# The attention mask put into PSUM in quarters of TensorE's array

### What is the reference?

```python
def local_attention(q, k, v):              # b, h, n, d; w = 32; nw = n // w
    bq = q.reshape(b, h, nw, w, d)
    bk2, bv2 = look(bk), look(bv)          # the window before joined to each window
    mask = (it < jb) | (it > jb + w) | (jb == -1)
    sim = jnp.einsum('bhwie,bhwje->bhwij', bq, bk2) * QK_SCALE
    sim = jnp.where(mask, -jnp.finfo(sim.dtype).max, sim)
    attn = jax.nn.softmax(sim, -1)
    out = jnp.einsum('bhwij,bhwje->bhwie', attn, bv2)
    return out.reshape(b, h, n, d)
```

### What was edited?

The mask was two products of the whole array (128x128, 384 columns), one for each bank. Now a product of a single column comes first, with the wait ahead of it; then four products on the quarters, each with a 64x64 block of the identity and 64 rows of the mask. The mask's table is changed so that both halves of its rows hold the same pattern, and the start's variant is chosen by `s` and the block `c`.

```diff
 def band_masks():
-    i, j = np.arange(P)[:, None], np.arange(KB)[None, :]
-    seen = (j >= i % QB) & (j <= i % QB + WINDOW)
-    start = seen & ((i >= QB) | (j >= WINDOW))
+    i, j = np.arange(P)[:, None] % QB, np.arange(KB)[None, :]
+    seen = (j >= i) & (j <= i + WINDOW)
+    start = seen & (j >= WINDOW)
...
-                    for r in range(2):
-                        mul(bS[:, r * 512:r * 512 + 4 * KB], idb[:], mk[:, 1 if s else 0], start=True, stop=False,
-                            skip_group_check=True)
+
+                    mul(bS[:, 0:1], idb[:], idb[:, 0:1], start=True, stop=True, skip_group_check=True)
+                    for c in range(2):
+                        for r in range(2):
+                            rows = slice(r * DH, (r + 1) * DH)
+                            mul(bS[c * QB:(c + 1) * QB, r * 512:r * 512 + 4 * KB], idb[rows, r * DH:(r + 1) * DH],
+                                mk[rows, 1 if s or c else 0], start=True, stop=False, tile_position=(r * DH, c * QB),
+                                skip_group_check=True)
```

### Where does the old version spend its time?

One profiled execution on the slowest core, in us unless ns is written; L12 is line 12 of the kernel. 1 busy time (PEld: TensorE's weight loads), 2 busy tenths in 40 slices (PEclk: granted clock), 3 DMA queues, 4 the chain that ended last, 5 costly groups with the idle time before them and its releaser, 6 DMA issues. The chain is left out here.

```text
span 5920.3 us, 137436 instructions
## 1 busy us (share of the span) xinstructions
PE 5030.9 (85%) x44320; PEld 3349.6 (57%) x44320; DVE 4286.4 (72%) x8929; ACT 3878.1 (66%) x12978; POOL 3164.2 (53%) x3668
## 2 busy tenths in 40 slices
PE   7997799999999999999999999999999655777765
PEld 5776455555555555555555555555555314666654
DVE  4443788777888777878877888778887336888864
ACT  6663566666666666666666666666666347999960
POOL 0000666656665666566666666566656105898860
PEclk8887899999999999999999999999999767777776
DMA  0000211121112211122111211122111110000002
GB/s 16 14 14 32 65 46 48 48 62 49 48 48 54 57 46 48 46 61 55 48 48 46 64 48 48 47 57 55 48 46 46 39 53 8 0 0 0 0 12 89
DMA packets 215676, 245.78 MB, mean 42 GB/s; under 512 B 18281, under 2 KB 195570, under 8 KB 214002
## 3 DMA queue, kind: packets, MB, share of 16 engines
q1 hardware_dynamic: 215026, 237.48, 14.5%
HBM read 38.22 MB, written 16.78 MB: 9 GB/s over the span
## 5 line engine op out<-in xcount | busy, mean ns | idle before, releaser
L829 POOL TENSOR_TENSOR rot<-mm 128x512 f32<-128x512 f32 x768 | 1081.6, 1418 | 699.5 <-DVE mm L601 699.5
L705 ACT ACTIVATE Pm<-bS,nm 128x96 f32<-128x96 f32 x3072 | 994.9, 340 | 2.4 <-DVE nm L567 1.8
L823 POOL TENSOR_TENSOR rot<-rot,ir 128x1024 f32<-128x1024 f32 x384 | 791.2, 2082 | 19.0 <-POOL ir L147 7.4
L754 ACT ACTIVATE qT<-bM 128x512 f32<-128x512 f32 x384 | 229.3, 597 | 711.0 <-PE bM L464 711.0
L417 PEld LDWEIGHTS bO<-PT,Vb 96*64 96x64 f32 x12288 | 420.4, 137 | 481.9 <-ACT PT L719 344.5
L705 ACT ACTIVATION_READ_ACCUMULATOR Pm<-bS,nm 128x1 f32 x3072 | 635.1, 207 | 0.0
L1117 ACT ACTIVATE n_dA<-ssm_dt,n_A 128x64 f32 (+1 forms) x2048 | 613.6, 374 | 0.2 <-DVE n_A L1223 0.2
L417 PE MATMUL bO<-PT,Vb 96*64 96x64 f32 x12288 | 526.5, 228 | 86.5 <-ACT PT L719 83.3
L738 ACT ACTIVATE sq<-bA 128x512 f32<-128x512 f32 x384 | 228.7, 595 | 559.2 <-PE bA L429 559.2
L464 PE MATMUL bM<-idn,rot 128*128 128x128 f32 x3072 | 491.4, 283 | 115.8 <-ACT qT L754 48.3
L1076 PE MATMUL n_bS<-ssm_bc,n_idn 128*128 (+1 forms) x2112 | 368.4, 348 | 228.8 <-ACT n_Bs L1129 204.1
(11 more groups left out here) (244 smaller groups left out, 11082.5 us busy)
## 6 DMA issues: line engine op xcount, KB each, us to landing
Vb<-Vn SPq DMA_DIRECT2D x192, 384.0 KB, 4.1
Vb<-Vn SPq DMA_DIRECT2D x192, 256.0 KB, 3.9
Vb<-Vn SPq DMA_DIRECT2D x192, 96.0 KB, 3.9
Wqk<-f_wqk SPq DMA_DIRECT2D x6, 1024.0 KB, 5.7
xq<-xT SPq DMA_DIRECT2D x48, 128.0 KB, 2.6
xw<-xT SPq DMA_DIRECT2D x48, 128.0 KB, 3.2
xf<-xT SPq DMA_DIRECT2D x48, 128.0 KB, 2.3
xq<-xT SPq DMA_DIRECT2D x48, 127.8 KB, 2.7
```

Source lines behind the costliest of these rows:

```text
L705: w = f(Pm[:, n % 2, i], bS[:, half * 512 + k * KB:half * 512 + (k + 1) * KB], ACT.Exp, bias=nm[:, n % 2, i:i + 1], scale=1.0, accum_out=s ...
L823: tt(a, a, inv.unsqueeze(3).broadcast_to([P, T4, HG, DH]), ALU.mult).then_inc(s_kn, 1)
L829: tt(rot[:, par, j], mm[:, j % 2, 0], mm[:, j % 2, 1], ALU.add).then_inc(s_rope, 1)
```

### How fast was the old version?

| what | value |
|---|---|
| median of 3 runs | 5923.22 us (5916.66 to 5923.33) |
| profiled execution, its time and its span | 5922.3 us, 5920.3 us |
| busy over the span: TensorE, VectorE, ScalarE, GpSimd | 85%, 72%, 66%, 53% |
| score products, first and last start | 629.5 us, 4629.5 us |
| from 2,000 to 3,000 us: TensorE, VectorE, ScalarE, GpSimd busy | 919.16, 800.90, 670.57, 605.41 us |
| granted TensorE clock there | 1.00 |

### What was predicted before the run?

The prediction took TensorE, in a ring with ScalarE, to bound the local layers. Saving 0.14 us in each of 384 score steps gives 54 us, of which 80%, 43 us, counts: 5,880 us, range 5,850 to 5,918.

### Faster or slower?

The kernel needs nearly the same time, 0.45% less.

The changed kernel takes 5896.62 us (median of 15 runs, 5889.42 to 5916.68), beside 5923.22 us for the kernel before on the same chip: 26.6 us less, ratio 0.9955 (95% interval 0.9945 to 0.9964). The profiled execution's span fell from 5920.3 us to 5891.8 us.

A forecast was written before the change was run, and what follows sets the result against it.

The forecast's parts named there:

- the quarters overlap: In the mask on TensorE: four quarter products stream at once in 0.17 us, after about 0.10 us for column and change.
- The feared serial quarters: In the mask: bf16 quarters do not overlap, 0.68 us, the step loses 0.36 us, about 6,060 us; slower given 0.08.
- the saving in a step: From the mask's start to the first score product: 0.28 us in place of 0.42, 0.14 us less per step.
- some is lost; I count 80%: Where transposes wait for normalised probabilities or values by DMA, part of the 54 us is lost; 80% leaves 43 us.
- the two terms: The score steps' saving, 0.14 us times 384, 54 us, and the share of it that counts, 80%, giving 43 us.

### Why was the prediction right in direction and too high in size?

**The main cause.** The mask in quarters frees 0.197 us of TensorE in each of 384 score steps, and, taken together, only three steps of eight pass it on, because in the other five GpSimd's and ScalarE's work decides when TensorE may go on: 3 x 0.197 x 48 iterations = 28 us, and 26.6 us were measured (5923.22 to 5896.62 us). The two agree no closer than to a few us, since the jump back of TensorE's loop also differs (0.82 and 0.65 us of mean idle time, 21 times, 3.6 us). A first product of 472 columns, which takes back 0.2 us, left the time as fast as the change (25.8 us less than before) when it stood in steps 2 to 6, and left no gain (ratio 1.0013) when it stood in steps 0, 1 and 7. With three quarters of GpSimd's scaling left out, the same change brought 67.7 us (5850.72 to 5783.00 us). That GpSimd's chain holds steps 2 to 5 is shown by this; that ScalarE holds step 6 is read from the traces alone, as no run shortened its gelu.

**Right: the quarters overlap.** The forecast was 0.10 us for the single column and the change to quarters, then four streams at once. Measured: 0.11 us, and four quarters of 347 ns through in 0.36 us. The Trainium skill, "TensorE: Matmul & The Clock Gate", "Measured speedup vs the span model", gives packed products one duration plus about 4 ns for each further tile; the trace agrees (347 + 3 x 4 = 359 ns). The feared serial quarters, at 6,060 us, did not come.

**Too low: the saving in a step.** The forecast counted 0.14 us, up to the first score (0.10 and 0.17 us, put together as 0.28, in place of 0.42). Measured: 0.134 us there (0.428 to 0.294 us from the step's first product), and 0.06 us more among the scores, which was not foreseen. The weights of the first scores now load while the mask still streams: their load (PEld) starts 0.02 us after the quarters of the mask, at 2396.01 us, where before weight loading stood idle for 0.32 us between the mask's weights and theirs. With that the pause behind the first four scores is gone: the second four follow after 0.083 us in place of 0.134 us. That the earlier load is what ends the pause was not tested.

**Wrong: the share that counts.** The step that failed was "some is lost; I count 80%". It came out at 35% (26.6 of 76 us). I had followed the waits of one step, ScalarE waiting 1.10 us for TensorE's transposes, and taken the step for all; it is step 3, in which nothing is gained. Three things hold the other steps.

*Steps 2 and 3: a chain through GpSimd.* The maxima of step 2 wait for VectorE's own normalising and not for the scores, as forecast. Behind them VectorE starts a root, GpSimd refines it and then scales queries and keys in two long products. Timeline of steps 2 and 3, the kernel before (TensorE's mask, VectorE's maxima, GpSimd's first small product, its scaling, VectorE's normalising and next maxima):

```profile
2402.86 0.50 PE L377 MATMUL bS<-mk,idb 128*128 128x384 bf16 x2 [0.52 <-ACT Pm L705]
...
2404.32 0.95 DVE L567 TENSOR_REDUCE nm<-bS 128x8 f32<-128x768 f32 x1
...
2405.86 0.24 POOL L141 TENSOR_TENSOR yr<-ir 128x32 f32<-128x32 f32 x1 [2.41 <-DVE ir L132]
...
2409.80 3.76 POOL L823 TENSOR_TENSOR rot<-rot,ir 128x1024 f32<-128x1024 f32 x2
...
2412.39 1.99 DVE L578 TENSOR_TENSOR Pm<-Pm,rc 128x768 f32<-128x768 f32 x1
2414.30 0.94 DVE L567 TENSOR_REDUCE nm<-bS 128x8 f32<-128x768 f32 x1
```

The same of the changed kernel:

```profile
2386.76 0.18 PE L377 MATMUL bS<-idb 128*128 128x1 bf16 x1 [0.52 <-ACT Pm L710]
...
2393.71 3.76 POOL L828 TENSOR_TENSOR rot<-rot,ir 128x1024 f32<-128x1024 f32 x2
...
2396.10 2.19 DVE L583 TENSOR_TENSOR Pm<-Pm,rc 128x768 f32<-128x768 f32 x1
2398.21 0.94 DVE L572 TENSOR_REDUCE nm<-bS 128x8 f32<-128x768 f32 x1
```

From step 2's mask to the scaling 6.94 and 6.95 us pass: TensorE has no part in it. The normalising starts 0.2 us sooner after that mask (9.53 and 9.34 us) and lasts 0.2 us longer (1.99 and 2.19 us), so it ends at the same distance, 11.52 and 11.53 us. Step 3's maxima wait for it, and step 3 gives back what step 2 had gained. The same operation takes 0.96 us where GpSimd is idle; here it ends about 0.8 us after GpSimd's scaling, in both traces. The Trainium skill, "SBUF — State Buffer", "SBUF: two separate sides", says that VectorE with two SBUF inputs and GpSimd take a shared pair of ports in turn, each for a whole instruction; the trace agrees with that.

*Steps 4 and 5: the same chain, by its data.* The scaling starts 8.31 us after step 4's mask in both kernels, and step 5's transposes read what it scaled. Step 4's mask, GpSimd's scaling and TensorE in step 5, the kernel before:

```profile
2422.55 0.48 PE L377 MATMUL bS<-mk,idb 128*128 128x384 bf16 x2 [0.89 <-DVE kT L627]
...
2430.85 4.48 POOL L823 TENSOR_TENSOR rot<-rot,ir 128x1024 f32<-128x1024 f32 x2
2431.49 0.49 PE L377 MATMUL bS<-mk,idb 128*128 128x384 bf16 x2
2431.90 0.89 PE L385 MATMUL bS<-kT,qT 64*64 64x96 f32 x32
2432.90 0.63 PE L464 MATMUL bM<-idn,rot 128*128 128x128 f32 x4
```

and the changed one:

```profile
2406.45 0.16 PE L377 MATMUL bS<-idb 128*128 128x1 bf16 x1 [0.89 <-DVE kT L632]
...
2414.76 4.48 POOL L828 TENSOR_TENSOR rot<-rot,ir 128x1024 f32<-128x1024 f32 x2
2415.20 0.17 PE L377 MATMUL bS<-idb 128*128 128x1 bf16 x1
...
2415.48 0.83 PE L390 MATMUL bS<-kT,qT 64*64 64x96 f32 x32
2416.81 0.63 PE L469 MATMUL bM<-idn,rot 128*128 128x128 f32 x4 [0.50 <-POOL rot L828]
```

The scores are done sooner, and TensorE waits 0.50 us for GpSimd: the transposes start 2.05 us after the scaling in both kernels, and so 1.61 us after step 5's mask in place of 1.41 us, so that step 5 gives back what step 4 had gained and loses its own.

*Step 6: ScalarE's gelu.* Before ScalarE takes the squares of this step it does the feed-forward gelu with a table load. ScalarE, the kernel before, then the changed one:

```profile
2442.24 1.28 ACT L773 ACT_TABLE_LOAD   x1
...
2445.35 0.58 ACT L738 ACTIVATE sq<-bA 128x512 f32<-128x512 f32 x1
```

```profile
2426.16 1.28 ACT L778 ACT_TABLE_LOAD   x1
...
2429.26 0.58 ACT L743 ACTIVATE sq<-bA 128x512 f32<-128x512 f32 x1
```

The squares start 3.55 us after the mask in both (masks at 2441.80 and 2425.71 us), whatever TensorE does. Over the 32 middle iterations the distances named here, 6.94, 8.31, 2.05 and 3.55 us, vary by 0.02 us at most, in both traces.

So of the two terms one was too small (54 us in place of 76 us) and one far too large (80% in place of 35%), and in part they cancelled: 43 us forecast, 26.6 us measured. That it came out inside the range is in part luck.

What the single column costs by itself stays open: a kernel whose first quarter carries the wait was not tried.

### What carries over to other kernels?

A saving repeated in every step is worth only the steps in which that engine sets the pace: compare the steps of a period one by one, and look in each for an engine whose work has a fixed distance from an earlier event. To test where a saving counts, take it back in some steps by a wider operand, so that the instructions stay the same; a mixed program changes its own code, and in one of two such kernels here that alone cost as much as the effect (27 of 28 us). Once a chain on another engine is known to hold the steps, shortening it pays twice: leaving out three quarters of GpSimd's scaling brought 65 us alone and 41 us more of this change (67.7 in place of 26.6 us).

### What did the runs show of the hardware that I had not expected?

The jump back of TensorE's loop is not free, and it depends on the code: 0.65 to 0.95 us of mean idle time in seven of the eight kernels traced here, and 1.84 us in the one with quarters in steps 0, 1 and 7 and whole-array masks in the others, which cost that kernel about 21 us over 21 jumps. The Trainium skill, "Runtime: NRT & Kernel Launch", "Instruction fetch mechanics", says that a taken branch out of the pages at hand stalls until the target has been fetched; the idle time at the jump, with no releaser in the profile, agrees.

The packets of the traces' instruction queue (q8, 16 KB each) show what differs in the slow kernel. In every kernel one of them begins 2.1 to 2.2 us before TensorE ends its last product ahead of the jump. In the seven kernels it takes 1.1 to 1.4 us (means of 21 jumps), and the first product behind the jump starts 1.8 us after it has landed (1.64 to 1.96 us at single jumps). In the slow kernel another such packet begins only 0.7 us ahead of it (median; 4 to 10 us in the others), it takes 2.0 us, and the product starts 1.96 us after it. So about 0.9 of the 1.02 us that this jump lasts longer than in the kernel before lie in that packet. That it carries the instructions TensorE waits for is read from these times and was not tested, and a packet in the trace does not say whose instructions it holds.

Weights for quarters load while products still stream through the same quarters: the scores' loads began 0.02 us after the mask's products, which last 0.35 us. From a whole-array product to quarters the weight path had stood idle for 0.32 us.
